# SyncE requests the source rows of the message layer's picks three groups later in its order

### What does this kernel compute?

```python
source, target = (edge_index[0], edge_index[1])
m_in = jnp.concatenate([x[source], x[target], edge_attr], axis=-1)   # 64 + 64 + 32 columns
m = jax.nn.silu(m_in @ w1 + b1) @ w2 + b2
agg = jax.ops.segment_sum(m, target, num_segments=x.shape[0])
u_in = jnp.concatenate([x, agg], axis=-1)
upd = jax.nn.silu(u_in @ w3 + b3) @ w4 + b4
return _layernorm(x + upd, gamma, beta)
```

### What does the change do?

The request for the source rows of fetch q was issued in iteration g = 2q-3 of SyncE's loop; it is now issued in iteration g = 2q. The wait in `src2_in` for the pick of fetch q-2 and the buffer that it uses are the same.

```diff
             for g in range(G):
                 drow_in(0, g, g % 2)
                 ea_in(g, g % 2)
-                if g % 2 and 2 <= g // 2 + 2 < PICKS2:
-                    src2_in(g // 2 + 2, g // 2 % 2)
+                if g % 2 == 0 and 2 <= g // 2 < PICKS2:
+                    src2_in(g // 2, g // 2 % 2)
```

### What does the profiler show before the change?

The page is one execution under the profiler, slowest core; times in us unless marked ns, Lnnn a source line. Parts: engine busy times, 40 slices in busy tenths (PEclk is TensorE's granted clock), DMA queues, the critical chain, the costliest instruction groups (busy, mean ns, idle before and its releaser), DMA issues.

```text
span 2335.6 us, 31755 instructions
## 1 busy us (share of the span) xinstructions
PE 1514.5 (65%) x9338; PEld 1400.9 (60%) x9338; DVE 1145.7 (49%) x3777; ACT 657.3 (28%) x1568; POOL 1408.4 (60%) x1463
## 2 busy tenths in 40 slices
PE   7243333334599999857877777778966335656773
PEld 3243333334499998856767777777934325656763
DVE  6221111112688888664454454544653225446587
ACT  4000000000397878133343343333331111111120
POOL 2677777774677777627565454554205777777760
PEclk9655555555687888676676676666976656666777
DMA  7613132230112122112232222222234223323220
GB/s 262 205 27 98 26 98 50 57 71 18 38 41 46 45 45 46 24 37 58 52 70 47 52 48 48 50 50 60 52 138 165 79 75 78 79 70 85 73 71 14
DMA packets 155006, 160.36 MB, mean 69 GB/s; under 512 B 101274, under 2 KB 107850, under 8 KB 153869
## 3 DMA queue, kind: packets, MB, share of 16 engines
q1 hardware_dynamic: 107964, 90.38, 13.5%
q0 software_dynamic: 46880, 67.96, 13.0%
HBM read 121.26 MB, written 44.36 MB: 71 GB/s over the span
## 4 chain that ended last, share of the span: by engine, by line
POOL 36%; PE 34%; issue 13%; DMA 7%; DVE 7%; SPq 1%; ACT 1%; POOLq 0%; DVEq 0%; ACTq 0%
POOL flat L575 36%; PE ps L1440 6%; PE ps L1308 6%; PE ps L1321 6%; PE ps L1453 5%; DMA flat<-edge_attr_by_slot 4%; PE ps L1438 4%; PE ps L1339 3%; DMA table<-flat 2%; PE ps L1431 1%; DVE oh L768 1%; PE ps L1280 1%; PE ps L1271 1%; PE ps L1296 1%; SPq L511 0%
## 5 line engine op out<-in xcount | busy, mean ns | idle before, releaser
L575 POOL DMA_INDIRECT flat<-table,flat x1039 | 1010.0, 972 | 602.0 <-issue 319.5
L1339 PE MATMUL ps<-flat,oh 128*128 x1664 | 323.5, 376 | 343.0 <-DMA flat<-table,flat 324.1
L768 DVE TENSOR_SCALAR oh<-iota_n,drel 128x128 f32<-128x128 f32 x1112 | 236.4, 300 | 586.6 <-PE ps L1339 427.9
L1339 PEld LDWEIGHTS ps<-flat,oh 128*128 128x128 f32 x1664 | 307.7, 286 | 357.9 <-issue 355.8
L575 POOL DMA_INDIRECT flat<-table,tile_idx x391 | 379.3, 970 | 230.8 <-issue 118.9
L1503 PE MATMUL ps<-qn,ohT 128*128 x832 | 166.7, 383 | 103.3 <-DVE ohT L774 99.8
L1321 PE MATMUL ps<-uvT,flat 128*128 128x192 bf16 x2200 | 220.9, 270 | 15.6 <-ACT flat L1153 15.2
L1321 PEld LDWEIGHTS ps<-uvT,flat 128*128 128x128 bf16 x2200 | 214.7, 110 | 21.2 <-issue 15.8
L1503 PEld LDWEIGHTS ps<-qn,ohT 128*128 128x128 f32 x832 | 157.1, 290 | 109.3 <-issue 108.8
L789 DVE TENSOR_SCALAR flat<-flat,iota_node 128x512 bf16<-128x512 f32 x330 | 189.1, 573 | 10.9
L1440 PEld LDWEIGHTS ps<-uvT,ohT 128*128 128x128 f32 x832 | 175.3, 291 | 15.3
(11 more groups left out here) (297 smaller groups left out, 1776.4 us busy)
## 6 DMA issues: line engine op xcount, KB each, us to landing
table<-flat SPq DMA_DIRECT2D x52, 512.0 KB, 4.2
drow<-slot_node SPq DMA_DIRECT2D x104, 256.0 KB, 3.5
flat<-table,flat POOLq DMA_INDIRECT x1039
flat<-edge_attr_by_slot SPq DMA_DIRECT2D x52, 128.0 KB, 4.5
flat<-table,tile_idx POOLq DMA_INDIRECT x391
edge_attr_padded<-edge_attr SPq DMA_DIRECT2D x1, 6250.0 KB
flat<-tile_source SPq DMA_DIRECT2D x22, 256.0 KB
edge_attr_by_slot<-flat SPq DMA_DIRECT2D x2, 2048.0 KB, 6.7
```

The lines of the kernel that those rows point to most:

```text
L575: nc.gpsimd.indirect_dma_start(dest(t % PLACES), None, table, at_).then_inc(tile_gat[k % TRING], 16)
L768: last = V.tensor_scalar(to[:, j, :], iota_n[:], drel[:, bass.ds(g * SG + j, 1)], None, ALU.is_equal)
L1339: last = T.matmul(acc[:, bass.ds(n[j] * pitch + shift, width)], oh[:, b % 2, j, :], got[:, bass.ds(place[j], width)], start=False, stop=Tr ...
```

### How long did it take before?

| what | before |
|---|---|
| time, median of 3 | 2337.31 us |
| profiled execution: its time / its span | 2337.41 / 2335.6 us |
| granted TensorE clock, mean | 0.67 |
| TensorE matmuls, busy | 1514.5 us (65%) |
| VectorE busy | 1145.7 us (49%) |
| ScalarE busy | 657.3 us (28%) |
| GpSimd busy | 1408.4 us (60%) |
| loads of edge attributes (L507), issue to landing | 4.5 us |
| loads of slot numbers (L511), issue to landing | 3.5 us |
| one gather on GpSimd (L575), mean; idle before the next | 0.97 us; 0.30 us |

### Faster or slower?

Change in run time: -7.5%.

| what | before | after |
|---|---|---|
| time, median of 10 runs each | 2341.59 us | 2164.09 us (2155.72 to 2170.33) |
| ratio, 95% interval | | 0.925 (0.921 to 0.929): faster |
| profiled execution: its time / its span | 2337.41 / 2335.6 us | 2164.4 / 2162.6 us |
| granted TensorE clock, mean | 0.67 | 0.698 |
| message layer, first products (L1438) to first copy of the sums (L967) | 1054.0 to 1687.8 us | 1053.6 to 1511.9 us |

A forecast was written before the change was run, and what follows sets the result against it. The prediction took TensorE to bound the message layer, from about 1050 to 1680 us. From 2337 us it took 120 for the stall and 5 for the clock, giving 2212 us, range 2170 to 2255.

The forecast's parts named there:

- The stall: Message layer, TensorE waiting for edge attributes after each pick: about 21 x 6.0 = 126 us go, 120 of them counted.
- The late source rows: Message layer: source rows requested later still land in time, 21.5 us before first use, so no new wait on VectorE.
- The rival: Message layer: source rows land late, VectorE stalls 5.8 us in 21 pairs, 122 us, giving 2340 us; slower by over 1% 0.02.
- The clock: Message layer, TensorE: denser work could raise the granted clock and give 20 to 40 us more; only a few counted.
- close behind, but not the bound: Message layer: GpSimd's 14 gathers take 17.6 us a pair, against a pair falling from 28.6 to about 22.5 us.

### Why was the prediction right in its direction and too small?

The main cause of the outcome is the one that was forecast. SyncE issues all loads in one order, and its request for the next source rows waits until a pick has ended (the 50 matmuls with which TensorE opens a pair of groups). That wait had held back the edge attributes that TensorE needs right after the same pick. TensorE stood 124.9 us in the message layer for them before, in 21 places, and 0.9 us in the whole kernel after. With the edge attributes alone moved ahead of the request for source rows, the kernel took 2172.7 us against 2340.7 before; with the slot numbers alone moved ahead, 2310.5. The message layer became 176 us shorter: 125 of stall and, beyond it, 51 that TensorE's clock gave back.

**The stall.** "21 x 6.0 = 126 us of stall go, of which I keep 120" was right: 124.9 us measured.

**The late source rows.** That their later request would cost nothing was right: 14.4 us from request to first use in the pair shown, instead of the 21.5 forecast because the steps had become shorter, and no wait of VectorE or ScalarE for them in the layer. The rival, a stall of 5.8 us in each pair, didn't come.

**The clock: the step that failed.** The prediction saw that denser matmuls had gone with a higher clock in the layer before, said this "could give 20 to 40 us more; I take only a few of them", and put 5 us into the sum. Measured, the granted clock of the layer went from 0.69 to 0.82 and its 3122 matmul records from 508.8 to 412.6 us. Of these 96 us, 45 went into new waits, and 176 - 125 = 51 us came out of the layer's time, ten times the 5 of the sum. That idle time had held the clock down was shown by filling the stall of the old kernel with useless matmuls: the order of the loads stayed, TensorE had more to do, the layer's clock rose to 0.79, its useful matmuls took 62 us less, and the kernel went from 2340.7 to 2261.7 us. The Trainium skill, "TensorE: Matmul & The Clock Gate", section "What's actually happening", puts it as "the default state is throttled, and activity releases the throttle". The run with the filled stall agrees, 0.69 to 0.79. The gain isn't in proportion to the idle time, though: with the slot numbers alone moved ahead each stall fell from 5.95 to 4.25 us, but the clock was 0.68, and the matmuls took 516.7 us. Of the two levels, 1.2 and 2.4 GHz, a product of edge attributes showed 0.634 us at the lower and 0.382 us at the higher; the first was the median before and the second the median after.

**GpSimd: close behind, then in front.** The prediction had a pair of groups fall from 28.6 to about 22.5 us, against 17.6 us of gathers, and called GpSimd "close behind, but not the bound". The 28.6 us were one pair; from the third pick on the picks started 26.6 us apart on average. After the change they start 18.3 us apart, which is what 14 gathers at 1.31 us take, and GpSimd never waits in the layer, where it had waited 166 us for additions on VectorE. The waits that TensorE has instead, 45.3 us, were put at nothing: 124.9 + 96.2 - 45.3 = 176. In 11 places, 39.9 us of them, it waits for the transposed one-hots that VectorE builds from the slot numbers, and starts 0.1 us after they are done. With 52 gathers left out, the changed kernel fell from 2164.1 to 2097.1 us, by just the 67 us that these gathers take. So the gathers, and no longer TensorE, set the pace of the layer.

**The size.** 2164.1 us lies 6 us under the low end of the range, 2170. With the 51 us in place of 5 the sum would have been 2337 - 120 - 51 = 2166 us. That is close because the 51 are what was measured: the 96 us of the clock less the 45 of new waits, neither of which the prediction had worked out.

### What carries over to other kernels?

When one engine issues all loads in one order, look at each wait in that order for what stands behind it: a request that isn't urgent but waits for a late event must stand behind the loads that are wanted right after that event. Here moving a single load ahead of the request would have brought nearly all of it. When a regular stall of TensorE goes, allow for what the clock gives back besides the stall itself, and if it matters, try it: filling the stall with useless matmuls shows it, while making the stall a little shorter may give nothing back. Then ask which engine has the next longest work per step, over the mean of many steps and not in one: the gain runs on until that engine's work is reached, here 438 us of gathers. A busy time of TensorE at a mixed clock is not a floor.

### What did the runs show of the hardware that was not expected?

- 168 useless matmuls of zeros, eight in each of 21 stalls of about 6 us, made a kernel 3.3% faster (2340.7 to 2261.7 us), with a granted clock of 0.79 instead of 0.69 in the layer. Useless work and remaining idle time there made 127.3 us, as long as the 124.9 us of the old stall.
- TensorE's busy time for the same work wasn't fixed: the same 3122 records took 508.8, 412.6 and 365.7 us at clocks of 0.69, 0.82 and 0.92, with 125, 45 and 25 us of idle time. But with stalls shortened from 5.95 to 4.25 us each (89 us idle) they took 516.7 us, at 0.68.
- A load of 128 KB of edge attributes was used 5.0 us after its issue (mean of 21) with a load of slot numbers issued just ahead of it, and 3.9 us after without; TensorE's stall was 5.95 and 4.25 us. Why the load ahead of it costs that much wasn't tested.
